# Experts in 23 blocks of 128 tokens instead of 15 of 256, with tokens stationary in the first layer

## The chip, the cores and the metric

The kernel runs on all 8 cores of one Trainium2 chip, one sequence of the batch on each, with no exchange between cores. The metric is the device time of the slowest core in microseconds (us). Each core has a TensorE (PE; weight loads of the array are listed as PEld), VectorE (DVE), ScalarE (ACT), GpSimd (POOL), SyncE (SP) and 16 DMA engines.

## What is computed

One transformer layer per sequence of T = 2048 tokens of C = 1024: attention with relative positions, then a mixture of 8 experts with a hidden size of 2048, one expert per token.

```python
x = x + attention(layernorm(x))
def ffn(x, Wr, br, W1, b1, W2, b2):
    logits = tokens @ Wr + br
    probs = softmax(logits)
    expert = argmax(probs, axis=-1)
    max_prob = probs[expert]
    h = relu(einsum('td,edh->teh', tokens, W1) + b1)
    y = einsum('teh,ehd->ted', h, W2) + b2
    out = y[token's expert]
    return out * max_prob
x = x + ffn(layernorm(x))
```

## The kernel before

The program is written by hand in raw instructions with semaphores; every engine runs its list in the order in which it is written. The first two stages (projections, then attention with an order from `attention_order`) end at about 1250 us. They also route: every token's normalized row, its gate and its number are scattered to a table `xs`, sorted by expert, and x after attention lies in `x_spill`. The change leaves these stages alone but for the tables that they fill.

The expert stage is static: NB = 15 blocks of 256 tokens. DVE computes from the counts `n8` which expert each block belongs to (`eb`); an expert has as many blocks as its count needs, at least one, and blocks left over fall to expert 7. `steps` says in which order blocks run: from both ends in turn, so that even positions n walk up from expert 0 and odd positions walk down from expert 7, each with its own weight buffers (q = n % 2). Where a block has the same expert as the one before in its walk, its row index `widx_sb` is out of bounds and the weight DMA moves nothing.

For a block n:
- GpSimd gathers the rows (`rows`, L1293, into `xr_sb`, three deep), the residuals (`residuals`, L1322, into `xg_sb`, three deep), W1 (`weights1`, L1300) and W2 (`weights2`, L1307), and scatters the result (`rows_out`, L1328). All go through one queue, in order; the weight DMAs turn fp32 to bf16.
- TensorE (`turn`, L1139) transposes the rows to `ps_t`, DVE copies them to `xb_sb` (`rows_in`, L970).
- `first` (L1156): for each of 16 slices of 128 hidden units, 8 matmuls with the slice of W1 stationary and 256 tokens moving. The result has hidden units on the partitions, so ACT's ReLU with the bias per partition (L700) writes `hT_sb`, which the second layer takes as it is.
- `second` (L1176, bias L1178): for each half of 128 tokens and each 512 of the outputs, 16 matmuls with `hT_sb` stationary and one for the bias. DVE multiplies by the gate and adds the residual (`evacuate`, L948).

W1 of block n+2 is requested when all of `first(n)` is done, and TensorE waits for all its pieces before `first(n+2)`; likewise for W2. `ps_t` holds both the transposed rows and half of the second layer's output, so `turn(n)` waits for the evacuation of block n-2, and `first(n)` stands right behind `turn(n)`:

```python
for n in range(2, NB):
    turn(n)
    first(n)
    second(n - 1)
```

## Time and profile before

| | |
|---|---|
| median of 3 runs | 1850.11 us (1849.19 to 1870.06) |
| the profiled execution's own time | 1864.19 us |
| its span on the slowest core (core 1) | 1862.4 us |
| spans of the other cores | 1778.9 to 1847.2 us |
| TensorE busy, core 1 | 1425.8 us (77%) |
| DVE / ACT / GpSimd busy | 46% / 45% / 16% |
| DMA of core 1 | 349.64 MB, mean 188 GB/s |

The profile shows one execution on each core, and its page the slowest of them. Busy shares are means over stages with different limits, so they are read by stretches of time. A line of a group says what an instruction group writes and reads, how often it ran, its busy time, the mean of one, and what ended its engine's idle time before it. PEclk is the clock granted to TensorE as a share of 2.4 GHz.

### The profile page before, as it was taken

The page shows a single profiled execution, that of the slowest core. Times are in us where ns is not written, and L with a number is a line of the kernel's source. Part 1 is how long each engine was busy: PE and PEld are TensorE (multiplying, and loading weights), DVE is VectorE, ACT ScalarE, POOL GpSimd, SP SyncE. Part 2 cuts the span into 40 slices and gives each one's busy share as a digit, 9 for nine tenths or more (in the row PEclk, how much of TensorE's full clock was granted, in tenths as well). Part 3 has the DMA queues.
Part 4 walks back from the last instruction along what each step waited for, and adds up shares of the span by engine and source line. Part 5 has one row for each costly group of instructions (what it writes and reads, how often), then busy time and mean ns, then how long its engine had stood idle before and what let it go on. Part 6 is the DMA issues. An engine that isn't in the chain of part 4 may idle for free.

```text
span 1862.4 us, 42079 instructions; the slowest of 8 cores (1778.9 to 1862.4 us)
## 1 busy us (share of the span) xinstructions
PE 1425.8 (77%) x13397; PEld 910.7 (49%) x13397; DVE 865.0 (46%) x2266; ACT 838.9 (45%) x1540; POOL 305.3 (16%) x357
## 2 busy tenths in 40 slices
PE   0899957777777758787777776729888898888677
PEld 0444434554555535555555555517555555555443
DVE  3332134677777757787787878730111111111111
ACT  1333245777777656787676766502112111112110
POOL 6000010000000010000000001034343333333211
PEclk9999957899999978999999998959899877799889
DMA  9311076789999897999777768679648512799991
GB/s 185 88 55 48 4 140 183 228 283 290 302 331 312 273 244 236 282 286 286 234 254 236 257 207 228 185 144 182 119 79 162 108 49 61 133 182 173 188 203 69
DMA packets 190899, 349.64 MB, mean 188 GB/s; under 512 B 41852, under 2 KB 91020, under 8 KB 183522
## 3 DMA queue, kind: packets, MB, share of 16 engines
q1 hardware_dynamic: 154178, 245.03, 42.3%
q0 software_dynamic: 36512, 101.93, 29.5%
q8 instruction: 119, 1.95, 0.4%
q14 instruction: 90, 0.74, 0.2%
HBM read 419.13 MB, written 139.05 MB: 300 GB/s over the span
## 4 chain that ended last, share of the span: by engine, by line
PE 56%; issue 14%; DMA 12%; DVE 7%; ACT 7%; another core or an unknown queue 2%; POOL 1%; SPq 1%; DVEq 1%; ACTq 0%; POOLq 0%
PE ps_s L1156 14%; PE ps_t L1014 8%; PE ps_s L1038 6%; PE ps_t L1176 6%; PE ps_y L1176 6%; DMA bm<-p_sb 4%; PE ps_s L1100 4%; PE ps_s L1060 3%; PE ps_s L1033 3%; DMA rs<-prv_sb 3%; PE ps_y L1086 3%; ACT p_sb L672 2%; DVE s_sb L794 2%; PE ps_s L1053 2%; ACT pt_sb L710 2%
## 5 line engine op out<-in xcount | busy, mean ns | idle before, releaser
L661 ACT CAST prv_sb<-ps_s 128x512 bf16<-128x512 f32 (+3 forms) x448 | 241.5, 542 | 234.8 <-PE ps_s L1053 180.8
L672 ACT ACTIVATE p_sb<-s_sb,mx_sb 128x128 bf16<-128x128 f32 (+15 forms) x256 | 309.6, 1209 | 45.8 <-DVE mx_sb L794 22.7
L700 ACT ACTIVATE hT_sb<-ps_s,b1s_sb 128x256 bf16<-128x256 f32 x240 | 98.7, 472 | 492.8 <-PE ps_s L1156 344.3
L1156 PE MATMUL ps_s<-xb_sb,w_sb 128*128 128x256 bf16 x1792 | 253.6, 299 | 71.5 <-issue 28.6
L710 DVE COPY pt_sb<-ps_t 128x1024 bf16<-128x1024 bf16 (+7 forms) x480 | 262.9, 549 | 73.3 <-PE ps_t L1014 46.1
L1060 PE MATMUL ps_s<-k_sb,qz_sb 128*128 128x512 bf16 (+3 forms) x640 | 229.1, 360 | 87.7 <-DVE mx_sb L794 75.3
L794 DVE CUSTOM_DVE_ANT_0 s_sb<-ps_s,rel_sb,mx_sb 128x512 f32<-128x512 f32 (+3 forms) x384 | 247.6, 645 | 22.1 <-DVE mx_sb L794 15.8
L1156 PEld LDWEIGHTS ps_s<-xb_sb,w_sb 128*128 128x128 bf16 x1792 | 189.3, 107 | 120.6 <-issue 85.3
L1014 PE MATMUL ps_t<-eye_sb,p_sb 128*128 128x128 bf16 x2176 | 193.0, 225 | 52.8 <-ACT p_sb L672 36.0
L1014 PEld LDWEIGHTS ps_t<-eye_sb,p_sb 128*128 128x128 bf16 x2176 | 146.5, 100 | 155.8 <-issue 123.4
L948 DVE SCALAR_TENSOR_TENSOR xg_sb<-ps_t,gate_sb,xg_sb 128x512 f32<-128x512 f32 x30 | 22.5, 751 | 405.2 <-PE ps_t L1178 290.2
L794 DVE CUSTOM_DVE_ANT_0 s_sb<-ps_s,rel_sb 128x512 f32<-128x512 f32 (+3 forms) x256 | 163.4, 638 | 79.9 <-ACT p_sb L672 43.6
L1014 PE MATMUL ps_t<-eye_sb,pd_sb 128*128 128x128 bf16 x1600 | 136.9, 225 | 74.2 <-ACT pt_sb L710 51.8
L1053 PE MATMUL ps_s<-ekr_sb,q_sb 128*128 128x512 bf16 (+3 forms) x448 | 167.3, 374 | 20.7 <-ACT prv_sb L661 19.4
L1259 POOL COPY qz_sb<-q_sb 64x512 bf16<-64x512 bf16 x64 | 39.0, 609 | 804.2 <-PE ps_s L1060 781.2
L1014 PEld LDWEIGHTS ps_t<-eye_sb,pd_sb 128*128 128x128 bf16 x1600 | 102.5, 100 | 112.5 <-issue 100.3
L710 ACT COPY pt_sb<-ps_t 128x1024 bf16<-128x1024 bf16 (+7 forms) x160 | 125.7, 785 | 18.1 <-PE ps_t L1014 15.6
L1086 PE MATMUL ps_y<-v_sb,pt_sb 128*128 128x64 bf16 x2176 | 131.1, 196 | 0.1
L1176 PE MATMUL ps_t<-w_sb,hT_sb 128*128 128x512 bf16 x480 | 116.1, 398 | 9.2 <-DMA w_sb<-w,widx_sb 9.0
L1038 PE MATMUL ps_s<-xnT,wqkv_sb 128*128 128x512 bf16 x512 | 115.5, 386 | 7.1 <-ACT xnT L642 7.1
L1060 PEld LDWEIGHTS ps_s<-k_sb,qz_sb 128*128 128x128 bf16 x640 | 63.2, 99 | 107.4 <-issue 101.8
L1176 PE MATMUL ps_y<-w_sb,hT_sb 128*128 128x512 bf16 x480 | 114.7, 394 | 0.0
(147 smaller groups left out, 1544.3 us busy)
## 6 DMA issues: line engine op xcount, KB each, us to landing
rs<-prv_sb SPq DMA_DIRECT2D x72, 512.0 KB, 4.9
pd_sb<-bm SPq DMA_DIRECT2D x72, 512.0 KB, 6.3
rel_sb<-rs SPq DMA_DIRECT2D x64, 576.0 KB, 6.8
bm<-p_sb SPq DMA_DIRECT2D x64, 576.0 KB, 5.1
xt_sb<-x SPq DMA_DIRECT2D x32, 512.0 KB, 5.9
w_sb<-w POOLq DMA_DIRECT2D x12, 1024.0 KB, 17.7
x_spill<-xt_sb SPq DMA_DIRECT2D x16, 512.0 KB, 5.0
wqkv_sb<-w_attn POOLq DMA_DIRECT2D x24, 256.0 KB, 20.8
```

Of the source, the lines that this page charges most:

```text
L661: act.copy(prv(u, a, e), ps_s[k][:, 0:e - a]).then_inc(s_free[k], 1)
L672: act.activation(pw(u, 0, n), s_sb[:, u % 2 * T:u % 2 * T + n], AF.Exp, bias=neg_max(u, last), scale=-1.0, accum_out=sums(u)).then_inc(s_e ...
L700: act.activation(hT(n, m), ps_s[m // 2 % 4][:, m % 2 * 256:m % 2 * 256 + 256], AF.Relu, bias=b1s(n, m, m + 1)).then_inc(s_relu, 1)
L710: copy(pt_sb[:, (n % 3) * 1024:(n % 3) * 1024 + w], ps_t[k][:, 0:w]).then_inc(s_tfree[k], 1)
L794: dve.tensor_tensor_reduce(s_sb[:, u % 2 * T + a:u % 2 * T + e], ps_s[k][:, 0:e - a], bias, -1.0, 3.0e38 if b == 0 else neg_max(u, b - 1), ...
L1014: ins = pe.transpose(ps_t[k][:, cb * 128:(cb + 1) * 128], src[:, cb * 128:(cb + 1) * 128], eye_sb[:])
L1038: ins = pe.matmul(ps_s[k][:], wqkv_sb[:, wcol:wcol + 128], xnT[:, xcol:xcol + 512], start=(kk == 0), stop=(kk == 7))
L1053: pe.matmul(ps_s[k][:, 0:e - a], q_pair(u), ekr_sb[:, o + a:o + e], start=True, stop=True).then_inc(s_full[k], 1)
L1060: pe.matmul(ps_s[k][:, 0:e - a], q_alone(u), k_pair(u, a, e), start=True, stop=True).then_inc(s_full[k], 1)
L1086: ins = pe.matmul(ps_y[h // 8][:, (h % 8) * 64:(h % 8 + 1) * 64], pt_sb[:, o + j * 128:o + (j + 1) * 128], right, start=(opens and j == 0) ...
L1156: ins = pe.matmul(ps_s[m // 2 % 4][:, m % 2 * 256:m % 2 * 256 + 256], w1(q, kk, kk + 1)[:, m * 128:(m + 1) * 128], xb(n)[:, kk * 256:(kk + ...
L1176: pe.matmul(ps_o[2 * half + dc], hT(n, m)[:, half * 128:(half + 1) * 128], w2(q, m, m + 1)[:, dc * 512:(dc + 1) * 512], start=(m == 0), st ...
```

## The change

The blocks become 23 of 128 tokens. In `first` the tokens are stationary and W1 moves, 512 hidden units at a time over four banks of `ps_s`, so the hidden layer has tokens on the partitions: its bias can't be ACT's bias per partition any more and is added by four matmuls, and the ReLU's output `h_sb` is transposed on TensorE (`turn_hidden`) and copied by DVE (`hidden_in`) to `hT_sb`. All output goes to the two banks `ps_y`; `ps_t` serves transposes only. `turn(n + 2)` and `turn_hidden(n + 1)` stand inside `second(n)`. The weight buffers are as large as before, but weights are requested in larger pieces, each as soon as its last reader is done (`s_used1`, `s_used2`), and TensorE waits piece by piece. Rows and residuals have six buffers (NX). The biases of both layers lie in one table, `btab`.

```diff
-NB = 15
-NA = 8
+NB = 23
+NA = 12
+NX = 6
-PIECES = {0: [(0, 2), (2, 4), (4, 6), (6, 7), (7, 8)], 1: [(0, 2), (2, 4), (4, 6), (6, 8)]}
+PIECES1 = {0: [(0, 4), (4, 7), (7, 8)], 1: [(0, 4), (4, 8)]}
+PIECES2 = [(0, 8), (8, 16)]
...
             for n in range(NB):
-                act.wait_ge(s_b1, n + 1)
-                for m in range(16):
-                    if m % 2 == 0:
-                        act.wait_ge(s_h, 16 * n + m + 2)
-                    if n >= 2 and m == 0:
-                        act.wait_ge(s_o, 4 * (n - 1))
-                    act.activation(hT(n, m), ps_s[m // 2 % 4][:, m % 2 * 256:m % 2 * 256 + 256], AF.Relu,
-                                   bias=b1s(n, m, m + 1)).then_inc(s_relu, 1)
+                if n >= 1:
+                    tbank_ready(act, ("th", n - 1, 1))
+                for c in range(4):
+                    act.wait_ge(s_h, 4 * n + c + 1)
+                    act.activation(h_sb[:, c * 512:(c + 1) * 512], ps_f[c], AF.Relu, bias=cst_sb[:, 2:3]).then_inc(s_relu, 1)
...
+            def hidden_in(n):
+                if n >= 2:
+                    dve.wait_ge(s_o, 2 * (n - 1))
                 for half in range(2):
+                    k = tbank_ready(dve, ("th", n, half))
+                    dve.tensor_copy(hT(n, 8 * half, 8 * half + 8), ps_t[k][:]).then_inc(s_tfree[k], 1)
...
             for n in range(NB):
                 if n + 1 < NB:
-                    if n >= 1:
-                        evacuate(n - 1)
-                    biases1(n + 1)
-                    rows_in(n + 1)
-            evacuate(NB - 2)
-            evacuate(NB - 1)
+                    hidden_in(n + 1)
+                if n + 2 < NB:
+                    rows_in(n + 2)
+                if n + 3 < NB:
+                    tokens(n + 3)
+                evacuate(n)
...
             def first(n):
...
+                for kk in range(8):
+                    if n >= 2:
+                        for j, (k0, k1) in enumerate(PIECES1[q]):
+                            if kk == k0:
+                                pe.wait_ge(s_w1[q][j], 16 * (n // 2))
+                    if kk == 4:
...
+                        for c in range(4):
+                            pe.matmul(ps_f[c], ohx_sb[:, b * 128:(b + 1) * 128], bias_sb[:, C + c * 512:C + (c + 1) * 512],
+                                      start=False, stop=False)
+                    for c in range(4):
+                        if kk == 0 and n >= 1:
+                            pe.wait_ge(s_relu, 4 * (n - 1) + c + 1)
+                        ins = pe.matmul(ps_f[c], xb(n, kk), w1(q, kk, kk + 1)[:, c * 512:(c + 1) * 512],
+                                        start=(kk == 0), stop=(kk == 7))
+                        if kk == 7:
+                            ins.then_inc(s_h, 1)
+                    if kk < 7 and kk + 1 in [k1 for k0, k1 in PIECES1[q]]:
+                        ins.then_inc(s_used1[q], 1)
...
-            for n in range(2, NB):
-                turn(n)
-                first(n)
-                second(n - 1)
-            second(NB - 1)
+            for n in range(NB):
+                if n + 1 < NB:
+                    first(n + 1)
+                second(n, 0, 8)
+                if n + 1 < NB:
+                    turn_hidden(n + 1)
+                second(n, 8, 12)
+                if n + 2 < NB:
+                    turn(n + 2)
+                second(n, 12, 16)
...
             def weights1(n):
...
+                for j, (k0, k1) in enumerate(PIECES1[q]):
+                    if k1 < 8:
+                        gp.wait_ge(s_used1[q], (len(PIECES1[q]) - 1) * (n // 2 - 1) + j + 1)
+                    else:
+                        gp.wait_ge(s_h, 4 * (n - 1))
...
             for n in range(NB):
                 if n + 3 < NB:
+                    weights1(n + 3)
+                if n + 5 < NB:
+                    tbank_ready(gp, ("tx", max(n - 1, 0)))
+                    gp.wait_ge(s_mt, 2 * max(n - 1, 0) + 2)
+                    rows(n + 5)
+                if n + 3 < NB:
+                    residuals(n + 3)
+                if n >= 1:
+                    rows_out(n - 1)
                 if n + 2 < NB:
+                    weights2(n + 2)
```

On TensorE, in the late blocks, before: the end of one second layer, the turn of the next block's rows, its first layer, and the first quarter of the second layer of the block between (three more pairs like the last follow, one on ps_t and two on ps_y).

```order
L1176 MATMUL ps_y<-w_sb,hT_sb 128x512 x16
L1178 MATMUL ps_y<-bias_sb,ohx_sb 128x512
L1139 MATMUL ps_t<-eye_sb,xr_sb 128x128 x16
L1156 MATMUL ps_s<-xb_sb,w_sb 128x256 x128
L1176 MATMUL ps_t<-w_sb,hT_sb 128x512 x16
L1178 MATMUL ps_t<-bias_sb,ohx_sb 128x512
```

After, one round in the same place: the first layer of an odd block with its bias in the middle, then the second layer of the block before with the transposes of h and of the rows inside.

```order
L1152 MATMUL ps_s<-w_sb,xb_sb 128x512 x16
L1147 MATMUL ps_s<-bias_sb,ohx_sb 128x512 x4
L1152 MATMUL ps_s<-w_sb,xb_sb 128x512 x16
L1176 MATMUL ps_y<-bias_sb,ohx_sb 128x512
L1178 MATMUL ps_y<-w_sb,hT_sb 128x512
L1176 MATMUL ps_y<-bias_sb,ohx_sb 128x512
L1178 MATMUL ps_y<-w_sb,hT_sb 128x512 x15
L1004 MATMUL ps_t<-eye_sb,h_sb 128x128 x16
L1178 MATMUL ps_y<-w_sb,hT_sb 128x512 x8
L1004 MATMUL ps_t<-eye_sb,xr_sb 128x128 x8
L1178 MATMUL ps_y<-w_sb,hT_sb 128x512 x8
```

The transposes no longer stand between the end of a second layer and the start of a first layer, the copies that follow them have matmuls beside them, and the first layer has 36 matmuls of 512 columns in place of 128 of 256.

On GpSimd, one round of the expert stage before, with the semaphores waited for: rows, residuals, W1, W2, results.

```order
L1293 DMA xr_sb<-xs,ridx_sb 128x516 [waits s_tx,s_mt]
L1293 DMA xr_sb<-xs,ridx_sb 128x516
L1322 DMA xg_sb<-x_spill,tok_sb 128x1024 [waits s_mt,s_y1]
L1322 DMA xg_sb<-x_spill,tok_sb 128x1024
L1300 DMA w_sb<-w,widx_sb 128x4096 [waits s_h]
L1300 DMA w_sb<-w,widx_sb 128x4096 x2
L1300 DMA w_sb<-w,widx_sb 128x2048
L1300 DMA w10b_sb<-w,widx_sb 128x2048
L1307 DMA w_sb<-w,widx_sb 128x4096 [waits s_o]
L1307 DMA w_sb<-w,widx_sb 128x4096 x3
L1328 DMA y<-xg_sb,tok_sb 2048x1024 [waits s_ev] x2
```

After, one round: W1 first, each piece with a wait of its own, then rows, residuals, results, W2.

```order
L1310 DMA w_sb<-w,widx_sb 128x8192 [waits s_used10]
L1310 DMA w_sb<-w,widx_sb 128x6144 [waits s_used10]
L1310 DMA w10b_sb<-w,widx_sb 128x2048 [waits s_h]
L1299 DMA xr_sb<-xs,ridx_sb 128x516 [waits s_tfull0,s_mt]
L1336 DMA xg_sb<-x_spill,tok_sb 128x1024 [waits s_mt,s_y0]
L1342 DMA y<-xg_sb,tok_sb 2048x1024 [waits s_ev]
L1322 DMA w_sb<-w,widx_sb 128x8192 [waits s_used21]
L1322 DMA w_sb<-w,widx_sb 128x8192 [waits s_o]
```

The four issues of a W2 and the four or five of a W1 become two and two or three, the W1 issue moves ahead of the row DMAs, and a single row DMA stands where two stood.

## Rows read from the trace of the kernel before

**Rows 1.** Span and mean granted TensorE clock of the slowest core

```profile
core 1: 1862.4 us, clock 0.910
```

**Rows 2.** Windows of the expert stage: core 1, then 1600:1780 of cores 2 and 6

```profile
core 1: us, PE busy (x) PEld busy (x) DVE busy (x) ACT busy (x) POOL busy (x), PEclk, DMA share, GB/s
1256.00:1310.00 54.00, 49.74 (x372) 35.88 (x373) 7.86 (x19) 12.88 (x32) 23.33 (x27) 0.94 1.01 182
1620.00:1672.00 52.00, 47.13 (x266) 25.68 (x264) 7.29 (x13) 6.53 (x16) 16.84 (x17) 0.92 1.01 169
1700.00:1815.00 115.00, 85.13 (x553) 52.91 (x552) 14.37 (x29) 15.70 (x39) 27.42 (x28) 0.88 1.01 189
1250.00:1863.00 613.00, 516.94 (x3180) 315.93 (x3180) 74.89 (x148) 98.72 (x240) 204.14 (x207) 0.88 0.68 131
...
1600.00:1780.00 180.00, 156.37 (x1033) 98.39 (x1031) 23.33 (x44) 32.83 (x80) 56.98 (x57) 0.96 1.02 196
...
1600.00:1780.00 180.00, 149.58 (x928) 90.69 (x936) 24.06 (x45) 26.82 (x64) 46.16 (x46) 0.91 0.86 173
```

**Rows 3.** Timeline of TensorE, core 1: start, duration, group, idle before

```profile
1252.71 1.87 PE L1139 MATMUL ps_t<-eye_sb,xr_sb 128*128 128x128 bf16 x16 [20.50 <-DMA xr_sb<-xs,ridx_sb]
1257.06 1.65 PE L1156 MATMUL ps_s<-xb_sb,w_sb 128*128 128x256 bf16 x7 [2.48 <-DVE xb_sb L970]
...
1273.53 1.06 PE L1139 MATMUL ps_t<-eye_sb,xr_sb 128*128 128x128 bf16 x16
1275.79 14.13 PE L1156 MATMUL ps_s<-xb_sb,w_sb 128*128 128x256 bf16 x128 [1.20 <-DVE xb_sb L970]
1289.76 3.62 PE L1176 MATMUL ps_t<-w_sb,hT_sb 128*128 128x512 bf16 x16
1293.31 0.39 PE L1178 MATMUL ps_t<-bias_sb,ohx_sb 40*128 40x512 bf16 x1
...
1305.26 1.07 PE L1139 MATMUL ps_t<-eye_sb,xr_sb 128*128 128x128 bf16 x16
```

**Rows 4.** Groups of instructions, core 1, 1250 to 1863 us

```profile
L1156 PE MATMUL ps_s<-xb_sb,w_sb 128*128 128x256 bf16 x1792 | 253.6, 299 | 71.5 <-issue 28.6 <-DVE xb_sb L970 27.3 <-DMA w_sb<-w,widx_sb 15.3
...
L1176 PE MATMUL ps_t<-w_sb,hT_sb 128*128 128x512 bf16 x480 | 116.1, 398 | 9.2 <-DMA w_sb<-w,widx_sb 9.0 <-issue 0.3
...
L700 ACT ACTIVATE hT_sb<-ps_s,b1s_sb 128x256 bf16<-128x256 f32 x240 | 98.7, 472 | 492.8 <-PE ps_s L1156 344.3 <-issue 102.2 <-remote 46.2
...
L970 DVE COPY xb_sb<-ps_t 128x1024 bf16<-128x1024 bf16 x30 | 19.3, 682 | 22.6 <-PE ps_t L1139 20.9 <-remote 1.7
```

**Rows 5.** Timeline of TensorE inside a first layer, core 1

```profile
1316.36 0.27 PE L1156 MATMUL ps_s<-xb_sb,w_sb 128*128 128x256 bf16 x1 [0.98 <-issue]
```

**Rows 6.** Core 1: a piece of the chain, and two windows (columns as in rows 2)

```profile
1495.10 4.31 PE ps_y L1176 x16
...
100.00:150.00 50.00, 48.99 (x251) 23.04 (x250) 15.30 (x27) 17.78 (x31) 0.00 (x0) 1.00 0.13 43
1485.00:1635.00 150.00, 135.22 (x720) 75.38 (x719) 17.70 (x34) 20.66 (x50) 48.18 (x48) 0.79 0.42 89
```

**Rows 7.** DMA of core 1, 1250 to 1863 us

```profile
DMA packets 28152, 80.05 MB, mean 131 GB/s; under 512 B 15369, under 2 KB 15369, under 8 KB 21463
...
w_sb<-w POOLq DMA_DIRECT2D x8, 1024.0 KB
```

**Rows 8.** Timeline of GpSimd and TensorE around two loads, core 1

```profile
1254.59 2.25 POOL L1314 DMA_DIRECT2D w_sb<-w  x4
...
1730.86 1.04 POOL L1322 DMA_INDIRECT xg_sb<-x_spill,tok_sb  x1 [12.57 <-DMA y<-xg_sb,tok_sb]
...
1733.46 1.00 POOL L1300 DMA_INDIRECT w_sb<-w,widx_sb  x1 [0.27 <-issue]
...
1760.06 3.15 PE L1156 MATMUL ps_s<-xb_sb,w_sb 128*128 128x256 bf16 x14 [15.34 <-DMA w_sb<-w,widx_sb]
```

**Rows 9.** First instructions of TensorE, core 1

```profile
34.89 1.86 PE L1014 MATMUL ps_t<-eye_sb,xn_sb 128*128 128x128 bf16 x16 [34.89 <-DMA bt_sb<-b]
```

More of the change, by code:

```diff
@@ L307, in build @@
         s_ohx = sem("s_ohx")
-        s_xg = [sem(f"s_xg{k}") for k in range(3)]
+        s_xg = [sem(f"s_xg{k}") for k in range(NX)]
         s_h = sem("s_h")
@@ L312, in build @@
         s_ev = sem("s_ev")
-        s_y = [sem(f"s_y{k}") for k in range(3)]
+        s_y = [sem(f"s_y{k}") for k in range(NX)]
         with ExitStack() as actx:
@@ L940, in evacuate @@
             def evacuate(n):
[L942 removed]
+                dve.wait_ge(s_xg[n % NX], 16 * (n // NX + 1))
                 dve.wait_ge(s_mt, 2 * n + 2)
[L944 to L948 removed]
@@ L964, in rows_in, with tokens @@
+            def tokens(n):
+                b = steps[n]
+                m = n % NX * XW // 2
+                dve.wait_ge(s_rows[n % NX], 16 * (n // NX + 1))
+                dve.tensor_copy(gate(n), AP(xr_sb[:].bitcast(F32).tensor, m + 512, [[NX * XW // 2, 128], [1, 1]])).then_inc(s_mt, 1)
+                dve.tensor_tensor(token(n), AP(xr_sb[:].bitcast(I32).tensor, m + 513, [[NX * XW // 2, 128], [1, 1]]),
+                                  inv_sb[:, b:b + 1], ALU.add).then_inc(s_mt, 1)
             def rows_in(n):
@@ L984, in vector_prog @@
+            rows_in(0)
+            rows_in(1)
+            tokens(0)
             dve.wait_ge(s_rt, rt + 24)
@@ L1161, in second @@
[L1161 to L1179 removed]
+                b = steps[n]
@@ L1184, in tensor_prog @@
             turn(0)
+            turn(1)
             first(0)
-            turn(1)
-            first(1)
-            pe.wait_ge(s_ohx, 1)
-            pe.wait_ge(s_bld, 16)
-            second(0)
-            for n in range(2, NB):
-                turn(n)
-                first(n)
-                second(n - 1)
-            second(NB - 1)
+            turn_hidden(0)
+            for n in range(NB):
+                if n + 1 < NB:
[7 more added lines that the diff above has]
+                second(n, 12, 16)
         def gpsimd_prog(gp):
```

319 lines of the change are left out of this document (139 added, 180 removed).

## Prediction

> **What bounds the kernel now.** I read the spans of all cores first: the metric is the slowest core, and that is core 1 [rows 1]. I work on it and look at others where the load differs. The windows by stage come next: experts begin at about 1250 us and take 613 us, in which TensorE is busy for 517 us and the DMA engines are full for 0.68 of the time [rows 2]. Neither is the bound throughout, so the order of time decides. The TensorE timeline of two neighbouring blocks prices the work at full clock [rows 3]: 128 matmuls of the first layer in 1289.76-1275.79 = 13.97 us (109 ns each), the second layer in 1305.26-1289.76 = 15.5 us (16 matmuls 128x512 in 3.55 us, 222 ns each, and four bias matmuls), 16 transposes in 1.06 us (66 ns each). A block is 30.6 us and 15 of them 459 us.
>
> From the first turn (1252.7) to the end of core 1 are 609.7 us. The 151 us beside the 459 are, by the groups of instructions and the chain [rows 4]: 27.3 us in which each first layer waits for its xb copy; 15.3+9.0 us waiting for weights; 28.6 us "issue", for which the trace shows no releaser: inside a first layer the matmuls come singly, 0.9 us apart, as in [rows 5]; 10 us from the last matmul to the end; the rest, some 60 us, is a lower clock, since the stage has a granted clock of 0.88 [rows 2]. Part of that lies behind each xb wait, where the granted clock is 0.5 for a few matmuls, part is a stretch of 150 us at 0.79, in which 16 matmuls take 4.31 instead of 3.56 us [rows 6].
>
> The weights: one matrix (W1 or W2 of an expert) is four transfers of 1024 KB, 4.19 MB as it lands [rows 7]. Which blocks really load follows from the tokens of each expert. Worked out from the reference's inputs, core 1 has 276, 229, 278, 256, 274, 246, 240, 249. Before, positions n = 0, 1, 4, 6, 10, 11, 12, 13 load: from 1250 us on 6 W1 and 8 W2 = 14 matrices, 58.7 of the 80.05 MB of that window [rows 7]; 21.3 MB are rows of tokens. The loads lie bunched: four different experts follow each other at the end, and there the DMA engines are full and move 189 GB/s [rows 2]. One matrix costs 4.19/0.189 = 22.2 us. In that bunch the kernel loses its two waits for weights, the longer (15.34 us) because GpSimd stood 12.57 us at the residual gather, which needs a y transfer that is queued behind weights, before it could issue the W1 load [rows 8].
>
> By the Trainium skill ("HBM Reference", Specifications) two cores that stream from one HBM domain get about 358 GB/s each. The weights are read as fp32, 8.39 MB a matrix, so by the page it would be 23.4 us, an estimate from that page; the rows of token traffic share our window, and 22.2 us stays in the sum. With the page's figure the late stall below would grow by about 14 us.
>
> **The change part by part.** Work per block. The first layer has 32 matmuls 128x512 and 4 for the bias: 36 x 0.222 = 8.0 us. The second has 32+2: 34 x 0.222 = 7.55 us. Transposes are 24 (8 of x, 16 of h): 24 x 0.066 = 1.6 us. Together 17.15 us, x 23 = 394.4 us: 64 us less than before, all padding (2944 token rows instead of 3840).
>
> Boundaries. The turn of x for n+2 stands ahead of the last eight matmuls of the second layer (1.8 us), and its copy takes 0.68 us [rows 4]: the 27.3 us of waits go, and with them most of these low-clock starts. The turn of h waits for ReLU. ACT needs 472 ns for 256 columns [rows 4], for 512 I take 0.75 us (between 0.47 and 0.94), four of them 3.0 us, of which two hang over; eight steps of the second layer of the block before (3.6 us) cover that. Without this cover it would cost 2 to 3 us a block, as it does once, at block 0. DVE has 3 copies of 0.68, 2 evacuations of 0.75 and two small ones, 4.2 us of 17: free. GpSimd issues 7.5 DMAs a block at 1.3 us from one to the next (two issues between 1730.86 and 1733.46, [rows 8]), 9.8 of 17 us: free. Its waits for "piece used" each hold up the row gathers behind them by less than a block, and the six-deep xg and xr buffers give five blocks. The GpSimd wait of 12.57 us has no successor: y of six blocks ago.
>
> Ahead of the stage. PE's very first instruction waits for the bias table's loads, to 34.89 us [rows 9]. Two more DMAs of 0.55 us stand in front, +1 us (0 to 3). One row gather instead of two ahead of the first turn gives back 1.3 us. I set both to nothing: the turn begins at 1252.7, the first layer 4.3 us later.
>
> Start. W2 of block 0 is issued at 1254.6, and the DMA engines then give 182 GB/s [rows 2, 8], 23 us a matrix: it lands at 1280. Before, second(0) needed it at 1290, now at 1257+8+2.5 (low clock: the first layer of block 0 took 16.5 us instead of 14.0 [rows 3]) +3 (ReLU uncovered) +1+8 = 1279.6. W2 of block 1 comes after it and some 1.3 MB of rows (7 us), at 1310, and is wanted at 1281+9+8 = 1298. Sum of start losses 2.5+3+1+12.5 = 19 us.
>
> Reloads. Core 1 now loads at n = 0, 1, 6, 10, 13, 16, 17, 20, 21 (expert 4 is met from both ends): 7 W1 and 9 W2, two matrices more. Released piece by piece, W1 has from the middle of first(n-2) to first(n), 30 us, and W2 29 us: a single reload of 22 us each is hidden. But from the W1 of n=10 on there are 12 matrices, 50.3 MB, and 13 of the 19 real blocks' rows, 14.6 MB: 64.9 MB at 189 GB/s = 343 us, then half of second(21) and second(22), 12 us. TensorE's work over the same stretch (from the middle of first(8) on) is 4+14x8.0+16x9.15-2.6 = 260 us. So 355-260 = 95 us are lost: the DMA engines set the end. Two bounds: at 200 GB/s (core 2's 196 in its late window [rows 2]) 76 us, at 169 GB/s, the lowest full window, 136. I take 189, which is the same phase of the same core. The engines will not be full throughout: core 6 had 0.86 in its late window, cores 1 and 2 1.01 and 1.02 [rows 2]; I take 6% idle, 20 us (0 to 50).
>
> Unexplained issue gaps and low clock. They cost some 89 us on 459 us of work, 0.2 us per us. Where DMA sets the pace they are absorbed; the first ten blocks hold 10 x 17.15 = 171 us of work, so at most 34 us. With no wait between blocks and half as many row DMAs per block I take half, 17 us.
>
> Sum for the profiled run: 1252.7+4.3+394.4+19+95+20+17+10 = 1812 us, against 1862.4. The profiled run took 1864.2 where the median is 1850.1, so 14 us off: 1798 us, 2.8% less.
>
> **Rivals.** (A) The slower clock takes the PE-bound part. For it: 150 us at 0.79 on core 1, 21% on each matmul, and the change leaves no wait between blocks. Against: in the projection stage TensorE was busy 49 of 50 us at a granted 1.00 [rows 6]. All of the first ten blocks at that price are 171 x 0.21 = 36 us, with the issue gaps at their old rate (28.6/459 x 171 = 11) instead of the 17 in the sum: 1798+36+11-17 = 1828 us. The Trainium skill ("TensorE: Matmul & The Clock Gate", the part on the HAM clock gate) says that a die is held at 13/16 of its clock while several of its cores run dense matmuls; by that rule the outcome would be this rival, and the 1.00 of the projection stage, which all eight cores run together, speaks against it.
>
> (B) Reloads under contention, the one that ends slower. All cores now load 15 to 17 matrices in less time. If a core gets not 189 but 150 GB/s from block 10 on, the late stretch is 433+12 and the stall 185 us: 1798+90 = 1888. It breaks even with before at about 164 GB/s, and at 150 it is just 2% slower. For it: 169 GB/s in one full window, two matrices more. Against: core 2 kept 196 GB/s for 180 us [rows 2] while the others loaded too.
>
> (C) The reloads hide better than the byte sum says, for instance because weights arrive in pieces of twice the size at over 200 GB/s. With no late stall at all it would be 1798-95-20 = 1683; with half of it 1740. Against: no window of before shows such a rate for weights.
>
> (D) The change gives no less padding: 23 blocks always run, whatever the counts. Core 1 fills 19, the other four are computed on expert 7. That is in the sum, and costs 69 us that are really idle work, but they lie early (n = 1, 3, 5, 7) and don't load; it can't change the sign.
>
> **How the numbers follow.** Forecast, the end set by DMA with 0 to 50 us of idle around it and 169 to 200 GB/s: 0.60, 1765 to 1840. A 0.20, around 1828. B 0.10, 1845 to 1900. C 0.10, 1680 to 1760. A measurement of this kernel can tell about 2% from no change, so "the same" is 1813 to 1887. Faster: three quarters of the forecast's 0.60, all of C, a quarter of A: 0.60. Slower: under half of B plus a little, 0.06. The rest, 0.34, is the same. For the range I leave out C and most of B: 1757 to 1845.
>
> **What the profile after would show.** Right: first-layer blocks of 36 matmuls in 8.0 us; no xb wait; one wait for W2 near 1300 us; from about n=10 on, DMA share near 1.0 at 185 to 195 GB/s and TensorE waiting mainly for w_sb; two matrices more in the bytes (88 MB from 1250 us). Wrong: a DMA share under 0.8 in the last 200 us (then releases or GpSimd's order set the pace), a granted clock of 0.8 through the first ten blocks (A), GB/s under 165 at full share (B), or issue gaps that stay as large per block as now.

## The result, and the profile after

| | kernel before | changed kernel |
|---|---|---|
| median of 4 runs | 1854.76 us | 1799.96 us |
| lowest to highest | 1849.19 to 1870.06 | 1789.03 to 1822.7 |
| profiled run, own time | 1864.2 | 1789.0 |
| its slowest core | core 1, 1862.4 | core 1, 1787.5 |

The ratio is 0.9677 with a 95% interval of 0.9624 to 0.9731: 3.2% faster, where the forecast was 1798 us and a ratio of 0.972. Runs in which one die had a lower clock, such as the one of 1822.7 us, or which took over 1.5% more than the fastest of the same kernel, are left out of all ratios, and below of the ranges too. The size was forecast well, but partly by errors that cancel, and what made the kernel before slow was read only in part.

Spans of cores, the changed kernel and then the kernel before, whose core 1 is in [rows 1]:

```profile
core 1: 1787.5 us, clock 0.923
...
core 6: 1778.3 us, clock 0.918
core 7: 1758.6 us, clock 0.927
```

```profile
core 6: 1790.5 us, clock 0.928
core 7: 1778.9 us, clock 0.930
```

The ends alone mislead, since the stage does not begin at the same time: its first first-layer matmul stands at 1224.6 to 1259.2 us on the eight cores of the kernel before and at 1239.0 to 1266.6 us in the changed kernel. From that matmul to the end of the core, called stage time from here on, core 1 went from 605.3 to 530.4 us, core 6 from 539.8 to 516.1 and core 7 from 554.3 to 519.6. So core 1 gained 75 us, cores 6 and 7 only 24 and 35, and something that core 1 had before, and these two did not, went away. The waits of TensorE say what. First core 1 of the kernel before, then its core 7, then core 1 of the changed kernel, over the expert stage (columns: who waits, line, for whom; us in total, times, longest):

```profile
PE ps_s L1156 <- issue: 31.0, 41, 1.7
PE ps_s L1156 <- DVE xb_sb L970: 27.3, 14, 2.5
...
PE ps_s L1156 <- DMA w_sb<-w,widx_sb: 15.3, 1, 15.3
PE ps_t L1176 <- DMA w_sb<-w,widx_sb: 9.0, 1, 9.0
```

```profile
PE ps_s L1156 <- DVE xb_sb L970: 25.2, 13, 2.0
PE ps_t L1176 <- DMA w_sb<-w,widx_sb: 19.0, 2, 12.8
PE ps_t L1176 <- DMA w_sb<-w: 9.4, 1, 9.4
```

```profile
PE ps_y L1176 <- DMA w_sb<-w,widx_sb: 23.8, 5, 10.7
PE ps_s L1152 <- DMA w_sb<-w,widx_sb: 23.8, 3, 16.6
PE ps_y L1178 <- DMA w_sb<-w,widx_sb: 23.1, 6, 7.8
...
PE ps_s L1147 <- DMA w_sb<-w,widx_sb: 17.9, 3, 7.5
PE ps_y L1176 <- DMA w_sb<-w: 3.9, 1, 3.9
...
PE ps_s L1147 <- issue: 1.5, 1, 1.5
```

Core 7 of the kernel before has no row for "issue" at all. In the changed kernel the xb copy is gone from the list, "issue" is down to 1.5 us, and 92.5 us (the five DMA rows) are waits for weights, against 24.3 before. A boundary now looks like this (TensorE, core 1; compare [rows 3]):

```profile
1381.69 3.62 PE L1152 MATMUL ps_s<-w_sb,xb_sb 128*128 128x512 bf16 x16
...
1393.97 1.06 PE L1004 MATMUL ps_t<-eye_sb,h_sb 128*128 128x128 bf16 x16
1394.87 1.89 PE L1178 MATMUL ps_y<-w_sb,hT_sb 128*128 128x512 bf16 x8
1396.59 0.61 PE L1004 MATMUL ps_t<-eye_sb,xr_sb 128*128 128x128 bf16 x8
1397.04 1.89 PE L1178 MATMUL ps_y<-w_sb,hT_sb 128*128 128x512 bf16 x8
1398.77 3.62 PE L1152 MATMUL ps_s<-w_sb,xb_sb 128*128 128x512 bf16 x16
```

From one first layer to the next it is 1398.77-1381.69 = 17.08 us without a wait between; 17.15 was forecast. The windows of core 1 (columns as in [rows 2]; first the DMA-bound stretch as a whole) show this pace until 1500 us, and then the DMA engines full:

```profile
1420.00:1778.00 358.00, 283.01 (x1418) 125.34 (x1416) 52.57 (x102) 36.34 (x60) 102.33 (x102) 0.91 0.95 183
...
1400.00:1500.00 100.00, 99.12 (x544) 45.73 (x542) 19.10 (x38) 14.54 (x24) 44.20 (x44) 1.00 0.87 176
1500.00:1600.00 100.00, 79.31 (x410) 35.65 (x407) 16.29 (x34) 9.69 (x16) 35.14 (x35) 0.95 1.01 191
1600.00:1700.00 100.00, 73.47 (x355) 32.36 (x356) 12.04 (x24) 9.69 (x16) 23.11 (x23) 0.83 1.02 188
```

From 1400 to 1500 TensorE is busy 99% at a granted 1.00. After that the share of the DMA engines is 1.01 at 188 to 191 GB/s, and the granted clock falls as TensorE waits and starts again at 1.2 GHz: the 16 matmuls behind the 16.58 us wait shown below take 6.15 us, those of the boundary above 3.62. The bytes from 1250 to 1790 us answer to [rows 7]:

```profile
DMA packets 23322, 88.53 MB, mean 164 GB/s; under 512 B 13053, under 2 KB 13053, under 8 KB 18688
```

The start, TensorE of core 1: block 0's second layer waits for its W2, and the third first layer waits longer than anything else:

```profile
1281.93 0.58 PE L1176 MATMUL ps_y<-bias_sb,ohx_sb 40*128 40x512 bf16 x1 [3.85 <-DMA w_sb<-w]
...
1310.86 6.15 PE L1152 MATMUL ps_s<-w_sb,xb_sb 128*128 128x512 bf16 x16 [16.58 <-DMA w_sb<-w,widx_sb]
```

Block 2 uses the same expert as block 0, so this request moves nothing. Here is GpSimd: the request (1266.78) stands behind the 4 MB of block 1's W2 (1264.29), and TensorE gets its semaphore only some 44 us later. That the place in the queue is the reason is shown below, where the request is moved.

```profile
1264.29 2.23 POOL L1329 DMA_DIRECT2D w_sb<-w  x4
1266.78 1.05 POOL L1310 DMA_INDIRECT w_sb<-w,widx_sb  x1 [0.27 <-PE ps_s L1152]
```

### The profile page after: what moved, and what is told of

It reads as the page before. It is cut to its first block, busy times and chain, and to the rows that moved or that the text cites. A ratio compares the mean times of both kernels' runs of the same rounds, so it can differ in the third digit from the quotient of the medians.

```text
span 1787.5 us, 40114 instructions; the slowest of 8 cores (1758.6 to 1787.5 us)
## 1 busy us (share of the span) xinstructions
PE 1328.4 (74%) x12379; PEld 781.1 (44%) x12379; DVE 876.5 (49%) x2277; ACT 796.3 (45%) x1392; POOL 280.1 (16%) x322
## 4 chain that ended last, share of the span: by engine, by line
PE 43%; DMA 25%; issue 12%; ACT 8%; DVE 7%; another core or an unknown queue 2%; POOL 2%; SPq 1%; DVEq 1%; ACTq 0%; POOLq 0%
DMA w_sb<-w,widx_sb 13%; PE ps_t L1004 9%; PE ps_s L1028 6%; PE ps_y L1178 6%; DMA bm<-p_sb 5%; PE ps_s L1152 5%; DMA rs<-prv_sb 4%; PE ps_s L1090 4%; PE ps_s L1050 3%; PE ps_s L1023 3%; ACT p_sb L672 3%; PE ps_y L1076 3%; ACT pt_sb L707 2%; PE ps_s L1043 2%; DVE s_sb L793 2%
## 5 line engine op out<-in xcount | busy, mean ns | idle before, releaser
L698 ACT ACTIVATE h_sb<-ps_s,cst_sb 128x512 bf16<-128x512 f32 x92 | 55.7, 688 | 464.2 <-PE ps_s L1152 464.2
L1178 PE MATMUL ps_y<-w_sb,hT_sb 128*128 128x512 bf16 x736 | 187.4, 401 | 23.1 <-DMA w_sb<-w,widx_sb 23.1
L967 DVE COPY hT_sb<-ps_t 128x1024 bf16<-128x1024 bf16 x46 | 29.7, 686 | 355.8 <-PE ps_t L1004 355.8
L1152 PE MATMUL ps_s<-w_sb,xb_sb 128*128 128x512 bf16 x688 | 168.3, 400 | 23.9 <-DMA w_sb<-w,widx_sb 23.8
L1178 PEld LDWEIGHTS ps_y<-w_sb,hT_sb 128*128 128x128 bf16 x736 | 71.2, 102 | 113.0 <-issue 50.9
L1152 PEld LDWEIGHTS ps_s<-w_sb,xb_sb 128*128 128x128 bf16 x688 | 68.2, 102 | 119.7 <-issue 52.0
```

What stands on the lines that cost most here:

```text
L1152: ins = pe.matmul(ps_f[c], xb(n, kk), w1(q, kk, kk + 1)[:, c * 512:(c + 1) * 512], start=(kk == 0), stop=(kk == 7))
L1178: ins = pe.matmul(ps_y[dc][:], hT(n, m, m + 1), w2(q, m, m + 1)[:, dc * 512:(dc + 1) * 512], start=False, stop=(m == 15))
```

## The experiments

They ran on four chips, and the changed kernel itself was not run again on the first three: the two without reloads, the release and the cover on one; the 256 columns, the order of one request and the spare blocks on a second; the 128 columns and the kernel without rows on a third; the last two on a fourth. Stage times are compared across chips with care: those of the changed kernel's core 1 are 530.4 us here and 524.4 us on the fourth chip.

**Loads taken out of both kernels.** In the changed kernel, and likewise in the kernel before:

```diff
-            dve.tensor_scalar(wf, same, float(OUT), pcol_sb[:, 0:1], ALU.mult, ALU.add)
+            dve.tensor_scalar(wf, same, 0.0, float(OUT), ALU.mult, ALU.add)
```

> The changed kernel with every reload of expert weights left out: all row indices of the reload lie outside the table, so the requests are still issued and waited for but move nothing, and blocks from the third on are computed with the weights of the first two. Theory (DMA sets the last part): the 98 us that the changed kernel loses between the middle of its tenth block and its end go, and so do most of the 28 us lost in its first two blocks, so that the expert stage is 23 times 17.1 us plus ends, and the profiled time falls from 1789 to about 1690 us or a little below. Rival (order and hand-overs between TensorE, ScalarE and VectorE set the pace, and the waits on the weights only stand in for them): under 30 us gained, 1760 us or more.

Measured: the profiled run took 1705.2 us, its core 1 1698.0. Its stage time was 433 us (from 1265) instead of 530 (from 1257): 97 us less. That the run is not nearer to the expected 1690 us comes from this later start and from the waits at the start, which stay. What is left to wait for is at the start:

```profile
PE ps_s L1152 <- DMA w_sb<-w,widx_sb: 16.3, 1, 16.3
PE ps_y L1176 <- DMA w_sb<-w: 5.0, 1, 5.0
```

So weights cost the changed kernel 97 us, the late stall of the prediction, and the rival (under 30 us) is out. What I wrote of the first two blocks fell: their loads are not reloads, and the 16.3 us wait is still there though little but block 1's W2 moves at that time: 4.17 MB from 1283 to 1305 us. That points to the place in the queue.

> The kernel before with the same edit: no reload of expert weights moves anything, and blocks from the third on are computed with the weights of the first two. Theory: the kernel before is paced by TensorE for most of its stage and waits on weights only in its last third, so it gains 24 to 45 us, to 1810 to 1830 us. If it gains as much as the changed kernel (90 us or more), then the padded 256-token blocks cost it far less than the prediction's sum says.

Measured: 1820.1 to 1842.4 us, ratio to the kernel before 0.9847 (0.9778 to 0.9917), about 28 us gained (15 to 41). The gain is as expected, the times lie above the expected 1810 to 1830 us. The trace tells more. The profiled run took 1851.2 us, above this range, but the split between its cores is in the run of 1842.4 us too: core 1 ends at 1778.0 and core 7 at 1840.6. Waits of core 1 and then of core 7, same run, over the stage:

```profile
PE ps_s L1156 <- DVE xb_sb L970: 28.2, 15, 2.0
```

```profile
PE ps_s L1156 <- issue: 48.9, 67, 2.0
```

Core 1 ends at 1765.1 us and core 7 at 1849.6, with stage times of 514.5 and 589.2. Their work, bytes and waits for copies differ by 1.2 us and 0.6 MB at most; core 7 has 67 gaps. The groups of first-layer matmuls show, core 1 and then core 7, what a gap costs beside itself:

```profile
L1156 PE MATMUL ps_s<-xb_sb,w_sb 128*128 128x256 bf16 x1792 | 231.6, 288 | 28.2 <-DVE xb_sb L970 28.2
```

```profile
L1156 PE MATMUL ps_s<-xb_sb,w_sb 128*128 128x256 bf16 x1792 | 255.1, 297 | 76.5 <-issue 46.9 <-DVE xb_sb L970 29.4
```

47 us of idle and 23.5 us more busy time, since behind gaps matmuls take 0.21 instead of 0.11 us. So the gaps cost this core some 70 us. TensorE inside one of its first layers:

```profile
1479.32 0.82 PE L1156 MATMUL ps_s<-xb_sb,w_sb 128*128 128x256 bf16 x6
...
1481.06 0.27 PE L1156 MATMUL ps_s<-xb_sb,w10b_sb 128*128 128x256 bf16 x1 [0.47 <-issue]
1482.53 0.27 PE L1156 MATMUL ps_s<-xb_sb,w_sb 128*128 128x256 bf16 x1 [1.20 <-issue]
```

The first two layers have no gap. In most of the others TensorE runs smoothly for 5 to 8 us, some 46 to 61 matmuls, and then stumbles until 9 to 13 us after the start of the layer. That happens on cores 4 to 7 here (stage times of 547 to 589 us, against 514 to 518 on cores 0 to 3), and on cores 0 to 5 of the profile of before; cores 6 and 7 there have none, and end at 1790.5 and 1778.9 with all loads. Core 1 of these two runs without reloads also gives the gain of the change with neither loads nor gaps: 514 us for the stage against 433, 81 us.

**Release piece by piece undone.**

```diff
-                    if k1 < 8:
-                        gp.wait_ge(s_used1[q], (len(PIECES1[q]) - 1) * (n // 2 - 1) + j + 1)
-                    else:
-                        gp.wait_ge(s_h, 4 * (n - 1))
+                    gp.wait_ge(s_h, 4 * (n - 1))
...
-                    if j == 0:
-                        gp.wait_ge(s_used2[q], n // 2)
-                    else:
-                        gp.wait_ge(s_o, 2 * (n - 1))
+                    gp.wait_ge(s_o, 2 * (n - 1))
```

> The changed kernel with one part of the change undone: a piece of a weight matrix is asked for only when the whole matrix has been used (GpSimd waits for the end of the block's layer for every piece); TensorE still waits for the pieces one by one. Theory: from the tenth block on the queue of loads is behind anyway and a request made up to 8 us sooner lands no sooner, so 0 to 10 us slower (ratio to the kernel before 0.968 to 0.975). Rival (use and reload piece by piece is what brings the gain): 25 us or more slower, ratio 0.98 or above.

Measured: 1778.0, 1795.8 and 1795.8 us, ratio 0.9587 (0.9467 to 0.9706). Waits for weights on core 1 are 92.2 us in all, against 92.5. Its stage time on core 1 is 531.5 against 530.4 us, and the mean of all cores 521 against 518. Reloading by pieces brought nothing that can be told from noise; that a request made sooner only stands longer in the queue is the likely reason.

**The cover of the turns undone.** (Indentation and the rest as in the change.)

```diff
-                second(n, 0, 8)
+                second(n, 0, 16)
                 if n + 1 < NB:
                     turn_hidden(n + 1)
-                second(n, 8, 12)
                 if n + 2 < NB:
                     turn(n + 2)
-                second(n, 12, 16)
```

> The changed kernel with the two turns (of the next block's hidden values and of the rows two blocks on) behind the whole second layer and not between its parts, so that nothing lies between them and what needs the copies out of PSUM. Theory: each block in which TensorE sets the pace waits for one copy, 0.7 to 2.5 us; that is some 12 of the 23 blocks, 8 to 30 us; in the blocks that wait for weights it costs nothing. Ratio 0.973 to 0.985. Rival (the cover is worth nothing since the copies are waited for beside the weights): within 5 us of the changed kernel.

Measured: 1799.5 to 1804.4 us, ratio 0.9667 (0.9601 to 0.9734). Core 1, waits over the stage:

```profile
PE ps_s L1152 <- DVE xb_sb L959: 22.4, 19, 1.3
...
PE ps_t L1004 <- DVE hT_sb L967: 10.4, 21, 0.5
```

32.8 us of waits for copies are back, and a block takes 19.1 us instead of 17.1, where nothing else is waited for. The waits for weights fell from 92.5 to 74.6 us, so about 15 us should be left. The end of core 1, 1782.9 us, seems to deny it, but its stage began 18 us sooner than in the changed kernel (1257.11):

```profile
1238.70 4.99 PE L1152 MATMUL ps_s<-w_sb,xb_sb 128*128 128x512 bf16 x16
```

So its stage time is 544.2 us against 530.4: 14 us more, and on the eight cores 10 to 28 us more, 18 in the mean. Against the release experiment of the same chip the mean stage is 15 us longer and the mean time 12 us (1802.4 against 1789.9), though the intervals of the two ratios overlap. The estimate of 8 to 30 us holds; the ratio of 0.973 to 0.985 expected for it was too high. The weights hide about half of what the cover is worth.

**More instructions for the same work.** The first layer, and likewise its bias, in matmuls of 256 columns, then of 128. In both, the sums are not the reference's.

```diff
-                        ins = pe.matmul(ps_f[c], xb(n, kk), w1(q, kk, kk + 1)[:, c * 512:(c + 1) * 512],
-                                        start=(kk == 0), stop=(kk == 7))
+                        for o in (0, 256):        # then: (0, 128, 256, 384), 128 columns
+                            ins = pe.matmul(ps_f[c][:, o:o + 256], xb(n, kk),
+                                            w1(q, kk, kk + 1)[:, c * 512 + o:c * 512 + o + 256],
+                                            start=(kk == 0), stop=(kk == 7), skip_group_check=True)
```

> The changed kernel with every matmul of the first layer (and of its bias) as two of 256 columns, so twice the instructions and twice the loads of the same stationary tokens, at the rate of instructions of the kernel before; nothing else changes. Question: what became of the gaps of type issue, which in the kernel before stretched a first layer from 15.6 to 17 to 28 us. Theory (they come with the density of instructions on TensorE): they return, some first layers take 1 us or more longer than the rest, and the stage gets 10 us or more longer on most cores. Rival (they come from something else that the change took away, such as ScalarE's sixteen short instructions beside GpSimd's small requests): 32 matmuls of 222 ns turn into 64 of 111 ns, every first layer after the second keeps 8.0 us within 0.3, and the profiled time stays within 1% of 1789.

Measured: 1785.2 us; no gap in a first layer on any core, and every first layer without a wait takes 8.1 us. With the instructions of the kernel before per microsecond (72 matmuls in 8.1 us; 128 in 15.6 before), but for half as long, nothing happens. The rival held, so far. Stage times of cores 4 to 7 are 515 to 519 us.

> The changed kernel with every matmul of the first layer as four of 128 columns (its sums are then not those of the reference): four times the instructions, some 16 a microsecond with their weight loads, the densest stretch being now as long as or longer than the first layer of the kernel before. Theory (the issue gaps of the kernel before come when TensorE must be fed instructions too densely for too long): gaps of 0.4 to 2 us between matmuls of one first layer are back. Rival (they come from the rows' transfers or from GpSimd): a longer first layer, but an even one, with no interval over 0.35 us inside it except where it waits for weights.

Measured: 1814.8 us. Waits from 1300 to 1480 us, core 5 and then, for one first layer each, TensorE of core 1 and of core 5:

```profile
PE ps_s L1148 <- issue: 10.8, 18, 1.1
PE ps_s L1155 <- issue: 2.9, 6, 1.0
```

```profile
1374.27 3.74 PE L1155 MATMUL ps_s<-w_sb,xb_sb 128*128 128x128 bf16 x64
1377.94 1.06 PE L1148 MATMUL ps_s<-bias_sb,ohx_sb 40*128 40x128 bf16 x16
```

```profile
1350.67 3.18 PE L1155 MATMUL ps_s<-w_sb,xb_sb 128*128 128x128 bf16 x54
1354.20 0.44 PE L1155 MATMUL ps_s<-w_sb,xb_sb 128*128 128x128 bf16 x5 [0.35 <-issue]
1355.64 0.44 PE L1155 MATMUL ps_s<-w_sb,xb_sb 128*128 128x128 bf16 x5 [1.00 <-issue]
```

The gaps are back in the changed kernel, on cores 4 to 7 (10 to 15 us of "issue" in this stretch on each) and hardly on cores 0 to 3 (up to 3 us). Over the whole stage cores 4 to 7 need 543 to 562 us, 24 to 44 more than with 256 columns; cores 0 to 3 need at most 8 more. Nothing but the number and the width of the first layer's matmuls was changed: 144 matmuls in a first layer of 8.5 us, with their weight loads 34 instructions a microsecond, twice what I had put into the expectation. On cores 4 to 7 the gaps begin after 51 to 79 matmuls, about as many as in the kernel before, but after 3 to 5 us instead of 5 to 8, as the pace is twice as high. So many instructions in an unbroken dense stretch bring them on, by their number more than by the time they take, on cores that are prone to it. The number alone is not the whole condition, since the 72 matmuls of the 256-column layers show none.

**The kernel before without its rows.**

```diff
-            dve.tensor_scalar(inv_sb[:], inv_sb[:], float(OUT), None, ALU.mult)
+            dve.tensor_scalar(inv_sb[:], inv_sb[:], 0.0, float(OUT), ALU.mult, ALU.add)
```

> The kernel before with the indices of all its rows outside the tables: GpSimd issues the same requests for rows, residuals and results, but they move nothing (the experts compute on zeros and nothing is written). The weights are loaded as before. Theory A (the gaps inside first layers come from the rows' data, which move in many small packets): the gaps are gone on all cores and first layers take 14 to 15.6 us; the slowest core ends 30 to 60 us sooner. Theory B (they come from GpSimd issuing requests, or from the density of TensorE's instructions): first layers of 18 to 22 us remain on four or more cores, and the time falls by less than 15 us.

Measured: 1849.6 us (a second run, of 1882.6 us, is left out of the range), the kernel before beside it 1855.1 to 1870.4: some 14 us less than its mean, at the edge of what Theory B allows and too few runs for a ratio. The gaps decide. Bytes of core 1, and the waits of core 5:

```profile
DMA packets 29926, 62.32 MB, mean 102 GB/s; under 512 B 21642, under 2 KB 21642, under 8 KB 23068
```

```profile
PE ps_s L1156 <- issue: 45.4, 61, 2.1
```

18 of the 80 MB are gone, and core 5 stumbles (cores 4, 6 and 7 too, 25 to 34 us of "issue"); cores 0 to 3 of the same run do not. With the weights out in one experiment and the rows out in another, neither of the two is needed for the gaps; both at once were not taken out. Theory B holds; that it is the density and not GpSimd's issuing rests on the 128-column run on the same chip, in which the same four cores stumble while GpSimd and ScalarE have the programs of the changed kernel.

**Order of one request, and the spare blocks.** Three versions of the changed kernel:

```diff
-            first_weights2(1, last)
             weights1(2)
+            first_weights2(1, last)
```

> The changed kernel with one line moved: GpSimd asks for the third block's first-layer weights (which, for these inputs, are in place already, so the request moves nothing) ahead of the second block's W2 and not behind it. Theory: the third first layer waits 16.6 us only because its empty request stands behind 4 MB in the queue; it starts 13 to 17 us sooner, the second block's second layer then waits for its own weights, and the net is 8 to 9 us at the third block; since the releases of all later blocks come that much sooner, and the queue idles between them, 5 to 9 us are left at the end (1780 to 1784 profiled, ratio to before 0.5 points lower than the changed kernel's). Rival (the queue's bytes alone set the end): no difference, within 3 us.

Measured: 1775.3, 1777.6 and 1782.9 us, ratio 0.9525 (0.9384 to 0.9666; the kernel before spread widely on that chip). On core 1 the third first layer starts 39 us after the first instead of 54, then second(1) waits 7.75 us for its own W2, and the fourth starts 67 us after it instead of 73: 6 us, not 8 to 9. The 16.6 us wait is gone with the move of the request, so it was its place in the queue.

For the second edit, DVE computes from the eight block counts `nb8` how many of the 23 blocks are spare, and gives up to 12 - (blocks of experts 0 to 3) of them to expert 2 and the rest to expert 6. The start of an expert's blocks follows from `nb8` as before.

```diff
+            dve.tensor_reduce(low, nb8[:, 0:4], axis=AXX, op=ALU.add)
+            dve.tensor_reduce(spare, nb8, axis=AXX, op=ALU.add)
+            dve.tensor_scalar(low, low, -1.0, float(NA), ALU.mult, ALU.add)
+            dve.tensor_scalar(spare, spare, -1.0, float(NB), ALU.mult, ALU.add)
+            dve.tensor_scalar(low, low, 0.0, None, ALU.max)
+            dve.tensor_tensor(low, low, spare, ALU.min)
+            dve.tensor_tensor(spare, spare, low, ALU.subtract)
+            dve.tensor_tensor(nb8[:, 2:3], nb8[:, 2:3], low, ALU.add)
+            dve.tensor_tensor(nb8[:, 6:7], nb8[:, 6:7], spare, ALU.add)
```

> The changed kernel with its spare blocks (23 less those that the experts need) given to the third and the seventh expert and not all to the last, so that the fifth expert's blocks are no longer met from both ends where spare blocks allow it: 14 matrices of 4 MB are loaded after the start on most cores and not 16. Theory (the bytes of weights set the end): two matrices take 45 us of the queue, of which a part was hidden; 15 to 30 us faster than the changed kernel, so 1760 to 1775 profiled, ratio 0.95 to 0.96. Rival (when the buffers are released sets the end, not how much is loaded): within 6 us of the changed kernel.

Measured: 1765.5, 1773.6 and 1786.0 us, ratio 0.9474 (0.9333 to 0.9616). The interval is too wide to tell 15 us from 25.

> The spare blocks placed as in the run before and the one request moved as in the run before that. Theory: the gains add up in full or nearly, 20 to 38 us faster than the changed kernel, 1751 to 1769 profiled. Rival: the second edit gains nothing on top of the first.

Measured: 1762.4 and 1765.7 us, two runs, which is too little for a ratio. So the changed kernel and this version were run again side by side.

> The changed kernel itself, timed beside the next one on the same chip. If the issue gaps of the kernel before are what makes its slowest core late and the changed kernel has none, its time is again 1787 to 1800 us, whatever the kernel before takes on this chip (1855 to 1867 us).

> The changed kernel with both edits (spare blocks to the third and seventh expert, the third block's empty request ahead of the second block's W2), timed beside the changed kernel. Theory: 1760 to 1770 us, 25 to 35 us (1.4 to 1.9%) below the changed kernel's fast runs, ratio to the kernel before 0.945 to 0.955. Rival: what the two edits save at the start is given back at the end; the difference is under 12 us.

Measured: the changed kernel 1772.5 to 1786.9 us, ratio 0.9599 (0.9552 to 0.9647); with both edits 1743.1 to 1765.5, ratio 0.9489 (0.9433 to 0.9545). The means of five runs each are 1779.1 and 1758.4: 21 us, 1.2%, less than the 25 to 35 expected and more than the rival's 12. It beats both kernels. Core 1 of the two, 1250 to 1790 us, changed kernel and then with both edits:

```profile
DMA packets 22968, 87.06 MB, mean 161 GB/s; under 512 B 12941, under 2 KB 12941, under 8 KB 18448
```

```profile
DMA packets 23350, 80.22 MB, mean 149 GB/s; under 512 B 13702, under 2 KB 13702, under 8 KB 19228
```

Core 1 now ends at 1731.6 us (1770.3 without the edits), but core 2, which ends last, at 1764.0. Its waits from 1360 to 1440 us:

```profile
PE ps_y L1195 <- DMA w_sb<-w,widx_sb: 11.9, 2, 7.5
PE ps_y L1193 <- DMA w_sb<-w,widx_sb: 7.1, 2, 5.4
```

Both ends of the row of experts change expert within a few blocks there. The expectation that most cores load two matrices less did not hold: over the stage the bytes fall from 88.5 to 80.1 MB on cores 1, 2, 4 and 6, and the others had 80.1 already. Nor do the bytes alone rank the cores. Stage times fall by 52, 44 and 39 us on cores 1, 4 and 6, by 12 on core 2, and by 41 on core 5 with the same bytes, while core 3 needs 16 more (492.4 to 508.4). With the request alone moved core 5 had 513.7 us, against 515.1 in the changed kernel beside the last run, so its gain comes from the spare blocks. So where in the stage the loads fall counts too, and not only how many there are.

## Why the prediction was right, and where it was not

Its steps for core 1 of the profiled run, beside what was measured (the issue gaps and low clock as the remainder):

| step | forecast | measured |
|---|---|---|
| first matmul of the stage | 1257.0 us | 1257.1 |
| 23 blocks | 394.4 | 392.8 (17.08 each) |
| losses at the start | 19 | 27.5 (53.75 to the third first layer, 26.2 of work) |
| late stall, DMA-bound | 95 | 97.3 with the idle in it |
| DMA idle in that stretch | 20 | in the row above |
| issue gaps and low clock | 17 | 2.6 |
| after the last matmul | 10 | 10.2 |
| span | 1812 | 1787.5 |

**Ahead of the stage** the agreement to 0.1 us is luck. The first two stages are the same in every version but for the tables, and core 1 began its first layer at 1233.5 to 1272.5 us in the profiled runs of all of them. What moves this start was not looked into.

**The work** was right to 0.4%, and so was the absence of boundary waits: with ScalarE's 512 columns at 688 ns, inside the 0.47 to 0.94 that was bounded, all is covered. Undoing the cover costs 2.0 us a block, at the low end of the 2 to 3 forecast, and 14 us of core 1's stage.

**The late stall** was the step that carried the sum. The bytes came out at 88.5 MB for 88 forecast, the rate at 183 GB/s over the stretch and 188 to 191 in full windows for 189. From the middle of first(8), 1420, to the last matmul's end, 1777.3, are 357.3 us; 355 was the sum without idle. Taking the loads out gives 97 us back. Visible waits make 72 of the 97 (the 92.5 less the two at the start), the clock of 1.2 GHz behind each of them about 23 (283 us busy for 260 of work). A matrix at 188 to 191 GB/s is 22.0 to 22.3 us; the 23.4 us estimated from the Trainium skill ("HBM Reference", Specifications) would have put 14 us more on a stall that has none to spare, so here the trace's rate was the one to use.

**The 20 us of idle** were mis-sized: of the 357.3 us 355 are accounted for without them, which leaves 2 to 3. The 0.86 of core 6 that they came from [rows 2] was misread. Core 6 of the kernel before has shares of 1.02, 1.01 and 0.99 in the three windows of 50 us from 1600, and 0.11 from 1750 to 1780, behind its last load. So the window ran over the end of the loads, and that tail was in the sum already, as the 12 us for the last blocks. In the changed kernel core 1 has 0.98 to 1.05 from 1460 to 1760; what idle there is lies in the 40 us before, at 0.90 and 0.82.

**The start** failed in one step: I let second(1) be the one that waits for block 1's W2, and counted 12.5 us. But first(2) stands ahead of it on TensorE, and its empty request stands behind that W2 in the queue. Same transfer, another waiter 8 us of work earlier. The term should have been 27.5.

**The issue gaps** failed as a cause. I read [rows 5] as something that would stay at half its rate per block. It is gone because the first layer has 36 matmuls in 8 us instead of 128 in 15.6; with 144 in 8.5 us it was back. For the changed kernel that is an error of 14 us, but it changes what the gain is made of. On core 1, 1862.4 to 1787.5:

| | us |
|---|---|
| work, 459 to 393 | -66 |
| waits for the xb copy | -27 |
| issue gaps, 31.0 to 1.5 | -30 |
| waits for weights, 24.3 to 92.5 | +68 |
| slow clock and the rest, as the remainder | -20 |

Work and copies are 93 us and the weights take 68 back: 25 us, and cores 6 and 7 gained 24 and 35 in the stage. The other 50 are the gaps, and in the remainder the slow matmuls behind gaps and the stretch at 0.79 [rows 6]; how the remainder divides is not measured. Cores 6 and 7 had neither: no gap in any first layer, and no stretch at a granted clock between 0.5 and 1.00 in their traces.

**Low clock, rival A.** Core 1 of the changed kernel's profile has no stretch in the expert stage at a granted clock other than 1.00 and the 0.5 behind waits. By the Trainium skill ("TensorE: Matmul & The Clock Gate", the clock gate) a die would be held at 13/16 while several cores run dense matmuls; the row of 1400 to 1500 us, 99.12 of 100 us busy at 1.00, does not show that, though cores 0, 2 and 3 of its die were busy for 96, 80 and 84 of these 100 us. Cores 0 and 1 of the kernel before had 0.81, which is 13/16, for some 160 us, and cores 2 and 3 beside them did not. Why stays open.

**Rivals B, C and D.** The full windows are at 188 and 191 GB/s, so no contention of the kind that B needs (150). C wanted the loads hidden, and 92.5 us of waits say that they are not; the run without them, 1705 us, shows what that would have been worth. D says that the spare blocks at n = 1, 3, 5 and 7 load nothing. Block n = 1 does, as the prediction's own list of loads has it; the sum is not touched.

**From the profile to the median** I took off 14 us, as for the kernel before. For the changed kernel the profiled run was the fastest of four, 11 us below the median; in the later series it was 7 above. So the 14 us look like noise between runs, not like an offset. The 1798 owes its closeness to 1800 to this: the sum was 24.5 us too high, 14 came off, and the median lies 11 above the profile. The range did its work; the last digits did not.

## What to carry to other kernels

Rank the cores of the profile before costing a change: if cores with the same work end 70 us apart, ask first what the slow ones have, and price the change on both kinds. Measure a stage from its own first instruction: here its start moved by 20 us and more between runs, enough to hide the 14 us that the cover is worth. A transfer that moves nothing still waits its turn in its queue, so issue requests in the order in which their waiters come, not by size. Before you take an idle share from a window, see that the window does not run past the last load. Where weights set the end, count matrices and look at when they are wanted: finer release bought nothing, and spare blocks placed otherwise with one request moved bought 21 us, though they cost one core 16.

## What the runs showed of the hardware

- A long dense stretch of TensorE instructions makes it stumble on some cores and not on others of the same chip: first layers of 128 matmuls with their weight loads in 15.6 us cost core 7 of the kernel before without reloads 47 us of idle and 23 us of slow restarts. It begins after some 46 to 61 matmuls of a layer on this core, at 8 to 9 a microsecond, and after 51 to 79 in the version with 128 columns, at 17 a microsecond. It was cores 0 to 5 in one run of that code and 4 to 7 in two others. On the chip where cores 4 to 7 had it, the changed kernel without reloads had it on none, with every first layer from the fourth on at 8.0 us on the cores whose records are whole. What runs short there, and why on those cores, stays open.
- An indirect load whose indices are all out of bounds moves nothing but keeps its place: behind 4 MB in the same queue it cost TensorE a wait of 16.6 us, and ahead of them none.
- By the Trainium skill ("Runtime: NRT & Kernel Launch", Instruction fetch mechanics) instructions come in blocks of 16 KiB over a queue of their own, and the cost of passing from one block to the next is mostly hidden. The queue is in the trace of core 7 of the kernel before without reloads, 1250 to 1850 us:

```profile
q8 instruction: 26, 0.43, 0.3%
```

  26 packets for 0.43 MB agree with the block size. But core 1 of the same run, which has no gap, moves the same 26, and no such packet moves from 1479.5 to 1486 us on core 7, in the middle of the gaps above. So either the cost is not hidden on these cores, or the shortage lies elsewhere. Which of the two was not tried.
